# Value products in two groups of eight heads, FFN product in slot 10, first norm's statistics in slots 2 and 4

### Which function is being tuned?

```python
x = x + attention_a(layernorm(x))      # rotary q and k, softmax(q k^T / sqrt(8)) v, output product
x = x + ffn(layernorm(x))              # x @ W^T + b, plus a low-rank term folded into W
x = x + attention_b(layernorm(x))
x = x + ffn(layernorm(x))              # the same FFN weights
# attention: scores = einsum('bhtd,bhsd->bhts', q, k) / scale
#            out    = einsum('bhts,bhsd->bhtd', softmax(scores), v)
# layernorm: (x - mean) / sqrt(var + 1e-5), no gain, no shift
```

### Which lines change?

The value products of heads 0 to 7 are both issued in slot 10, those of heads 8 to 15 both in slot 2 of the next step (slot 18). ScalarE's copy to `o_sb` goes from slot 3 to slot 4, the FFN product `z` from slot 9 to slot 10, the first norm's statistics from slot 6 to slot 2, and its variance from slot 7 to slot 4. No instruction is added or taken away.

```diff
-PE_AT = {"x1T": 1, "xnT": 1, "q": 5, "mrow": 5, "k": 8, "z": 9, "y0": 13, "y1": 13, "v": 14}
-ACT_AT = {"x1T": 1, "xnT": 2, "o_sb": 3, "mrow": 5, "xn_0": 12, "xn_1": 13, "v": 14}
-DVE_AT = {"st2_0": 2, "aggr2": 3, "st1_0": 6, "st1_1": 6, "aggr1": 7, "x2_0": 10, "x2_1": 10,
+PE_AT = {"x1T": 1, "xnT": 1, "q": 5, "mrow": 5, "k": 8, "z": 10, "y0": 13, "y1": 13, "v": 14}
+ACT_AT = {"x1T": 1, "xnT": 2, "o_sb": 4, "mrow": 5, "xn_0": 12, "xn_1": 13, "v": 14}
+DVE_AT = {"st2_0": 2, "aggr2": 3, "st1_0": 2, "st1_1": 2, "aggr1": 4, "x2_0": 10, "x2_1": 10,
           "recip": 12, "x1": 14, "cos_q": 5, "cos_k": 8}
...
-QUADS_AT = {0: 6, 1: 10, 2: 14, 3: 18}
+QUADS_AT = {0: 10, 1: 10, 2: 18, 3: 18}
```

### What does the profiler show before the change?

The page is one execution under the profiler, slowest core; times in us unless marked ns, Lnnn a source line. Parts: engine busy times, 40 slices in busy tenths (PEclk is TensorE's granted clock), DMA queues, the critical chain, the costliest instruction groups (busy, mean ns, idle before and its releaser), DMA issues.

```text
span 993.9 us, 31064 instructions
## 1 busy us (share of the span) xinstructions
PE 962.6 (97%) x9716; PEld 647.5 (65%) x9716; DVE 845.3 (85%) x1901; ACT 824.6 (83%) x1795; POOL 677.6 (68%) x949
## 2 busy tenths in 40 slices
PE   5899999999999999999999999999999999999996
PEld 3666666666666666666666666666666666666654
DVE  6888898998899898888888888888888888888865
ACT  4388888888888888888888888888888888888773
POOL 4768888888888888986565655655655665665343
PEclk7999999999999999999999999999999999999998
DMA  5754565565565555556556556556555655655511
GB/s 157 201 168 132 147 172 149 156 164 153 143 169 158 153 153 166 148 147 168 147 156 169 151 140 171 147 147 173 148 150 164 166 146 152 170 155 130 149 48 43
DMA packets 144855, 149.74 MB, mean 151 GB/s; under 512 B 26346, under 2 KB 126954, under 8 KB 135578
## 3 DMA queue, kind: packets, MB, share of 16 engines
q1 hardware_dynamic: 144770, 148.68, 54.7%
HBM read 112.00 MB, written 34.60 MB: 148 GB/s over the span
## 4 chain that ended last, share of the span: by engine, by line
PE 78%; DMA 9%; SPq 6%; DVE 3%; issue 2%; ACT 1%; POOL 0%; POOLq 0%; DVEq 0%; ACTq 0%
PE ps_st L821 22%; PE ps_pv L851 21%; PE ps_mx L838 19%; DMA rs<-o_sb 4%; PE ps_small L922 3%; PE ps_small L888 3%; PE ps_small L914 2%; PE ps_small L908 2%; PE ps_small L891 2%; DVE mx L687 2%; SPq L368 2%; PE ps_small L877 1%; DMA qs<-mrow 1%; PE ps_small L898 1%; DMA ks<-k_dram 1%
## 5 line engine op out<-in xcount | busy, mean ns | idle before, releaser
L687 DVE TENSOR_REDUCE mx<-ps_mx 128x2 f32<-128x512 f32 x1024 | 669.7, 683 | 104.1 <-PE ps_mx L838 96.4
L561 ACT ACTIVATE pt<-ps_st 128x512 f32<-128x512 f32 x1024 | 580.2, 596 | 122.6 <-PE ps_st L821 115.8
L821 PE MATMUL ps_st<-qs,ks 102*128 102x256 bf16 x2048 | 392.2, 273 | 7.3 <-DMA qs<-mrow 3.5
L838 PE MATMUL ps_mx<-ks,qs 100*128 100x256 bf16 x2048 | 393.1, 273 | 5.5 <-DVE mx L687 3.3
L851 PE MATMUL ps_pv<-pt,vpad 128*32 128x256 f32 x4096 | 274.1, 385 | 0.5 <-ACT pt L561 0.5
L821 PEld LDWEIGHTS ps_st<-qs,ks 102*128 102x128 bf16 x2048 | 172.0, 97 | 149.1 <-issue 81.3
L838 PEld LDWEIGHTS ps_mx<-ks,qs 100*128 100x128 bf16 x2048 | 187.5, 98 | 54.7 <-DVE mx L687 21.1
L851 PEld LDWEIGHTS ps_pv<-pt,vpad 128*32 128x32 f32 x4096 | 106.8, 109 | 98.6 <-issue 36.7
L490 POOL TENSOR_TENSOR x1b<-x,pack_rows 128x256 f32<-128x256 f32 x64 | 46.6, 729 | 175.8 <-DVE x L733 145.3
L464 POOL TENSOR_TENSOR ctxw<-o_sb,rb 128x512 f32<-128x512 f32 x62 | 79.3, 1279 | 12.9 <-DMA rb<-scale_dram 12.8
L440 POOL TENSOR_TENSOR part<-rest,part 128x512 bf16<-128x512 f32 x62 | 71.8, 1158 | 4.9
(11 more groups left out here) (96 smaller groups left out, 1005.0 us busy)
## 6 DMA issues: line engine op xcount, KB each, us to landing
qs<-q_dram SPq DMA_DIRECT2D x63, 576.0 KB
ks<-k_dram SPq DMA_DIRECT2D x189, 192.0 KB
rb<-scale_dram SPq DMA_DIRECT2D x124, 128.0 KB
q_dram<-part SPq DMA_DIRECT2D x64, 192.0 KB
k_dram<-part SPq DMA_DIRECT2D x192, 64.0 KB
xa<-in_x SPq DMA_DIRECT2D x16, 256.0 KB, 2.9
xr<-in_x SPq DMA_DIRECT2D x16, 256.0 KB, 3.9
mid<-x SPq DMA_DIRECT2D x16, 256.0 KB, 5.4
```

Of the source, the lines that this page charges most:

```text
L561: nc.scalar.activation(pt[:, u, h % 4], ps_st[:, ST_BANK[h]], ACT.Exp, scale=float(D) ** -0.5).then_inc(exp_ok, 1)
L687: nc.vector.tensor_reduce(mx[:, n.ring(2, 2), :, h], ps_mx[:, h % 2], AX, ALU.max, negate=True).then_inc(mx_ok, 1)
L821: last = mm(ps_st[:, ST_BANK[h], s], ks[0:KALL, r, h, s * 128:s * 128 + 128], qs[0:KALL, r, h, :], start=True, stop=True)
L838: last = mm(ps_mx[:, h % 2, i], qs[0:KMAX, r, h, i * 128:i * 128 + 128], ks[0:KMAX, r, h, :], start=True, stop=True)
```

### How long did it take before?

| | before |
|---|---|
| profiled execution, us | 995.66 |
| its span, us | 993.9 |
| PE busy, us (share) | 962.6 (97%) |
| DVE busy, us (share) | 845.3 (85%) |
| ACT busy, us (share) | 824.6 (83%) |
| POOL busy, us (share) | 677.6 (68%) |
| chain that ended last: PE, DMA, SP queue, DVE | 78%, 9%, 6%, 3% |
| `ps_st` scores / `ps_mx` scores / value products on the chain | 22% / 19% / 21% |
| mean granted TensorE clock | 0.988 |

### What was predicted before the run?

The prediction took TensorE, busy 97% of the span, to bound the kernel where the change acts. From 995.7 us it took 41 for saved group edges and gave back 11, making 966 us, 8 times in 10 between 946 and 994.

### Faster or slower?

New time over old: 1.0282, so slower.

The changed kernel took 1026.78 us (median of 4 runs, 1024.99 to 1029.19), the kernel before 997.41 us in the same comparison: ratio 1.0282, 95% interval 1.0244 to 1.032. It is 29.4 us slower.

A forecast was written before the change was run, and what follows sets the result against it.

The forecast's parts named there:

- a group pays for its edges: At each group of value products TensorE pays 0.32 us for its two edges; four groups become two, saving 41 us.
- TensorE bounds the kernel: Where the change acts TensorE is busy 97% of the span, and VectorE waits 81.3 us for its row-maximum scores.
- a quarter of the gain: Some 11 us of the 41 us gain taken off, because scores reach ScalarE and VectorE in bursts.
- the bursts: A group of eight heads holds the scores some 1.9 us, so ScalarE and VectorE get work unevenly, with three and two banks.
- the moved statistics: Statistics in slot 2 and the second norm's update in slot 10 fall into long groups, where VectorE has time; no size given.
- The way to slower: Later result copy makes VectorE wait 0.76 us more per step for row sums; about 1008 us; slower by over 1%: 0.14.
- Two things named in passing: Within the slower case: VectorE's two banks full behind its row-sum wait, and longer waits for exponentials; no separate sizes.

### Why the kernel became slower and the prediction was wrong

The forecast was 966 us (946 to 994) and a kernel faster by over 1% with a chance of 0.70. It measured 1026.78 us, 29.4 us slower than before, ratio 1.0282 (1.0244 to 1.032).

**The main cause.** A group of eight heads keeps TensorE from making scores for 1.96 us, longer than the scores that lie in the banks give the emptying engines work. ScalarE runs out of scores behind each of the two groups, for 2.55 us in a step where it had been idle for 1.74. In the rest of the step it is busy without a break (12.53 of 15.08 us), so it can't make that up, and TensorE waits for free banks in the stretch that follows: 1.29 us in a step instead of 0.32. The step went from 14.57 to 15.08 us. With the two groups alone, every other job in its old slot, the kernel took 1036.2 us (ratio 1.0339); with the other moves alone 1003.88 us (1.0021).

Both emptying engines have a part in it. The list of waits puts most of the rise down to VectorE's two banks, for which TensorE's weight loads waited 53.5 us of 800 instead of 8.7. But with maxima over half of the keys, so that VectorE reads half as much for each, the two-group kernel still took 1024.21 us and the step still 15.07 us, and the waits moved to ScalarE's three banks (95.5 us of 800): ScalarE's side is enough for the loss. With exponentials for half of the queries as well it fell to 994.92 us, beside 993.04 us for the same kernel with four quads, and the loss was all but gone. That the small number of banks lets the idle time through to TensorE is read from the traces; no run changed that number.

**That a group pays for its edges: right, the size too high.** The prediction read 0.32 us for each group from the spacing of starts, 41 us in all. The trace shows 1.96 us for eight heads against 2 x 1.10, so 0.24 us, 31 us in all. It had taken the matmuls inside a quad at the mean distance of their starts, 0.049 us each, and the starts are not even (see the last section). The Trainium skill (TensorEngine Tiling (Array Packing), Key Properties) states that changing the tiling mode drains TensorE; the trace agrees with a cost at the change, 0.24 us for each group saved.

**That TensorE bounds the kernel: the root of the error.** It was read from its 97% busy share and from VectorE's waits for scores. Both hold for the average. Slot by slot the engines take turns: between two groups TensorE offers scores faster than the others empty them, and it waits for banks; inside a group they catch up. The quads, spread over slots 6, 10, 14 and 2, were the pauses in which they did so, and TensorE waited only 0.32 us in a step.

**That a quarter of the gain, 11 us, comes back: this is the step that failed.** The prediction named the bursts and the two and three banks, and then put a guess on them in place of a sum. The return is 0.97 us in a step, 62 us over 64 steps, twice what the edges gave. A sum was open to it, but a low one: a pause of 1.88 us, which it had worked out, against three full banks, at about 0.56 us for each exponential (three in 1.68 us in the kernel before), leaves ScalarE idle for 0.20 us in each of 128 groups, 26 us in all. That is more than twice the guess and still too little, because the banks are not full when a group starts: one exponential had its scores at one group and two at the other, and ScalarE was idle for 1.54 and 1.01 us. The Trainium skill (Perfetto Trace Analysis, Optimization Strategy) says of a gap that repeats on the engine that should be saturated that it can mean too little PSUM for the next tile; here the trace agrees, with TensorE's waits for both kinds of score bank behind both groups of the step.

**That the moved statistics help by using VectorE's time inside the long group: not shown.** They do run there, from 507.16 us, while the group lasts, but with them and the other moves the two-group kernel took 1026.78 us and without them 1036.2 us, with intervals of the ratios that meet. If the moves help, the traces point to the FFN product: in its old slot it waits for a bank (weight loads 17.1 us and matmuls 10.3 us of 800), one slot later it hardly does (0.6 us).

**The way to slower, a late copy of the result and a longer wait for the row sums, 1008 us: the wrong mechanism.** VectorE's wait for the row sums fell from 13.3 to 2.4 us of 800. Two things named in passing did happen. VectorE's two banks were full, with TensorE's weight loads waiting 53.5 us of 800 for them instead of 8.7, but not because of the row sums. And the waits for exponentials grew, only from 35.6 to 42.1 us in the changed kernel, but to 95.5 us once the maxima were short.

**What stays open.** Whether VectorE alone would be enough for the loss, as ScalarE is: short exponentials with full maxima were not tried. And how to have the 31 us of the edges over the whole run. With both engines short, a step in which TensorE waits for nothing takes 13.88 us with two groups and 14.22 with four quads, so the gain is there; but waits on transfers lengthen other steps (the rows of maxima hold TensorE for 36.6 us of 800 in the two-group kernel and 18.1 in the other) and appear to keep both kernels near 994 us, which no run isolated.

### What carries over to other kernels?

Before work on TensorE is put together to save changes of tile shape, ask how long the engines that empty its banks can go on without it. Banks times the time to empty one is the most that they can have (three exponentials here, 1.68 us); what is really in the banks when the joined piece starts can be less, one and two exponentials here, and is read from the timeline. If the piece is longer, the emptying engines fall idle, and when they are nearly as loaded as TensorE (83 to 85% here) they may not win that time back. A busy share of 97% doesn't say that TensorE sets the pace in every slot; read from the starts, slot by slot, who waits for whom. And shortening one of two engines that hold a third can leave the time where it was, as the other takes its place.

### What was not expected of the hardware?

The starts of a quad's sixteen value matmuls are not even. In the kernel before, four start within 0.02 us, and the next four 0.22 to 0.24 us after them (at 502.37, 502.61, 502.83 and 503.05); in the group of eight the eight fours follow each other in the same way. So sixteen more matmuls cost 0.86 us (1.96 - 1.10), four times 0.216, and the edges of a quad 1.10 - 0.86 = 0.24 us. The mean distance from the first start to the last leaves out the time of the last four, and an edge that is read with it comes out too high.

And halving the keys under each maximum brought the mean of one from 683 to 421 ns but the kernel only from 1002.5 to 1000.05 us, which is within its interval: an engine busy for 85% of the span did not set the time of the kernel with four quads.
